# Residual and bias of two output sums: a float32 tile made by GpSimd and two transposes, in place of a bias product and four identity products

### What does this kernel compute?

```python
h = p @ tok_Wp.T + tok_bp                        # [16 images, 36 tokens, 192]
q, k, v = heads(h @ w_qkv)                       # 12 heads of 64, window of 65 positions
a = softmax(q @ k_window / 8) @ v_window
h = layernorm(h + a @ w_out + b_out)             # first sum with a residual
gate = softmax(top2(softmax(relu(h @ Wg1 + bg1) @ Wg2 + bg2)))
y = three_experts(h @ Wqk + bqk, h @ Wv + bv)    # causal attention; one with a convolution on q
h = layernorm(h + (y * gate) @ Wp + bp)          # second sum with a residual
```

### What was edited?

GpSimd forms h + bias in float32, in one tile `h_res` with features on the partitions, once per group and layer. Two transposes of TensorE per token tile put it into the PSUM sum, and open it. The bias product, the four identity products, the `rows` step on TensorE and the `br` step on ScalarE and VectorE are gone. The second transpose has 66 columns, the last two of them outside the 192 that are used.

```diff
 PE_ORDER:   ... qk 3, [-rows 0,-] s 3 ...
 ACT_ORDER:  ... cq 3, ex 2, [-br 0,-] cq 4 ...
 DVE_ORDER:  ... sh 2, [-br 0,-] pm 0 ...

+RES_COLS = DIM - 128 + 2
+        h_res = sb("h_res", [128, GROUPS, NCH, GT])
...
@@ gpsimd
-            pool.wait_ge(ld_bias, 16)
-            for layer, col in enumerate((B_OUT, B_FFN)):
-                for c, width in enumerate((128, 64)):
-                    nc.gpsimd.tensor_tensor(diag[:, layer, 128 * c:128 * c + width], ident[:, 0:width],
-                                            bias[:, col + c:col + c + 1].broadcast_to([128, width]),
-                                            ALU.mult).then_inc(diag_s, 1)
             for p in range(3, PAIRS):
                 pair_lo(p)
+            pool.wait_ge(ld_bias, 16)
+            for g in range(GROUPS):
+                residual_rows(g, h_lo_s, B_OUT)
             pool.wait_ge(wo_hi_s, 1)
             (wo_lo, then ffn_lo, as before)
+            for g in range(GROUPS):
+                residual_rows(g, h1_lo_s, B_FFN)
+            def residual_rows(g, lo_done, col):
+                pool.wait_ge(lo_done, NCH * g + NCH)
+                n = pool_sums[0]
+                pool_sums[0] += 1
+                for c in range(NCH):
+                    nc.gpsimd.tensor_tensor(h_res[:, g, c], hcols(h_hi, g, c).bitcast(F32),
+                                            bias[:, col + c:col + c + 1].broadcast_to([128, GT]), ALU.add).then_inc(biased, 1)
+                for c in range(NCH):
+                    pool.wait_ge(biased, NCH * n + c + 1)
+                    nc.gpsimd.tensor_tensor(h_res[:, g, c], h_res[:, g, c], hcols(h_lo, g, c).bitcast(F32),
+                                            ALU.add).then_inc(h_res_s, 1)
@@ TensorE
             def residual(b, g, t, layer):
-                rows = tile_rows(t)
-                pe.wait_ge(rows_s, 1)
-                nc.tensor.matmul(b[0:rows, 0:DIM], ones_r[:, 0:rows], rows_r[:, layer], start=True, stop=False,
-                                 skip_group_check=True)
-                for c, width in enumerate((128, 64)):
-                    for part in (h_hi, h_lo):
-                        nc.tensor.matmul(b[0:rows, 128 * c:128 * c + width], htile(part, c, g, t), ident_r[:, 0:width],
-                                         start=False, stop=False, skip_group_check=True)
+                rows, cols = tile_rows(t), tile_cols(t)
+                pe.wait_ge(h_res_s, NCH * (GROUPS * layer + g) + NCH)
+                for c, width in enumerate((128, RES_COLS)):
+                    nc.tensor.matmul(b[0:rows, 128 * c:128 * c + width], h_res[0:width, g, c, cols],
+                                     ident[0:width, 0:width], start=(c == 0), stop=False, is_transpose=True,
+                                     skip_group_check=True)
```

More of the change, by code:

```diff
@@ L86 @@
 em 0, em 1, em 2, em 3, em 4, em 5, em 6, qk 0, em 7, em 8, em 9, qk 1, s 0, v 0 0, s 1, em 10, em 11
-v 0 1, t 0, qk 2, v 0 2, s 2, t 1, qk 3, rows 0, s 3, pv 0, qk 4, v 1 0, t 2, qk 5, pv 1, s 4, v 1 1, pv 2
+v 0 1, t 0, qk 2, v 0 2, s 2, t 1, qk 3, s 3, pv 0, qk 4, v 1 0, t 2, qk 5, pv 1, s 4, v 1 1, pv 2
 s 5, v 1 2, t 3, qk 6, pv 3, t 4, qk 7, s 6, t 5, pv 4, s 7, qk 8, pv 5, outa 0 0, outb 0 0, t 6, s 8
@@ L98 @@
 xs 11, wq 2, ex 0, ex 1, cv 0 0, wq 3, wq 4, cv 0 1, cq 2, sp 0, cv 0 2, hh 1, wq 5, sp 1, cq 3, ex 2
-br 0, cq 4, oh 0, cv 1 0, wo 0, ex 3, oh 1, cq 5, sp 2, oh 2, ex 4, cv 1 1, cv 1 2, sp 3, cq 6, ex 5, sp 4
+cq 4, oh 0, cv 1 0, wo 0, ex 3, oh 1, cq 5, sp 2, oh 2, ex 4, cv 1 1, cv 1 2, sp 3, cq 6, ex 5, sp 4
 oh 3, cq 7, ex 6, oh 4, sp 5, cq 8, ex 7, oh 5, sp 6, rs 0 0, rs 0 1, wf 0, rs 0 2, ex 8, cq 9, oh 6, h1 0
@@ L107 @@
 xs 0, xs 1, xs 2, xs 3, xs 4, xs 5, xs 6, hl 0, xs 7, xs 8, xs 9, wv 0, im 0, xs 10, sh 0, xs 11, sh 1
-nm 0, nm 1, hl 1, sh 2, br 0, pm 0, nm 2, sh 3, ol 0, nm 3, ol 1, sh 4, sh 5, ol 2, nm 4, nm 5, sh 6, ol 3
+nm 0, nm 1, hl 1, sh 2, pm 0, nm 2, sh 3, ol 0, nm 3, ol 1, sh 4, sh 5, ol 2, nm 4, nm 5, sh 6, ol 3
 nm 6, ol 4, sh 7, ol 5, st 0 0, nm 7, ap 0 0, st 0 1, sh 8, ap 0 1, st 0 2, ap 0 2, nm 8, h1 0, ol 6, sh 9
@@ L232, in vit_tower @@
         h_hi_s, h_lo_s = sem("h_hi_s"), sem("h_lo_s")
-        diag_s, ident_s, rows_hi_s, rows_s = (sem(s) for s in ("diag_s", "ident_s", "rows_hi_s", "rows_s"))
+        h_res_s, biased = sem("h_res_s"), sem("biased")
         projected, summed = sem("projected"), sem("summed")
@@ L284, in vit_tower @@
                 plan(kind, (key, 1), (outs_d, key + 1))
-            elif kind == "rows":
-                plan(kind, key, (rows_s, 1))
             elif kind == "gate":
@@ L321, in piece_of @@
             return [n for n, ks in enumerate((X_PIECES, X_LATER)[g]) if ks.start <= k < ks.stop][0]
-        ZEROED = 8
+        ZEROED = 4
         block = ctx.enter_context(nc.Block())
@@ L356, in _ @@
             pool.memset(g1_t[:], 0.0).then_inc(zeroed, 1)
-            pool.memset(ones_r[:].bitcast(F32), 0.0).then_inc(zeroed, 1)
-            pool.memset(ones_f[:], 1.0).then_inc(zeroed, 1)
             pool.memset(k_t[:, :, :, TOK:KEYS], 0.0).then_inc(zeroed, 1)
             pool.memset(edges[:], 0.0).then_inc(zeroed, 1)
-            pool.wait_ge(zeroed, 5)
+            pool.wait_ge(zeroed, 3)
             pool.memset(g1_t[32:33], 1.0).then_inc(zeroed, 1)
-            pool.memset(ones_r[0:1].bitcast(F32), 1.0).then_inc(zeroed, 1)
-            pool.memset(ones_r[32:33].bitcast(F32), 1.0).then_inc(zeroed, 1)
             pool.wait_ge(zeroed, ZEROED)
@@ L377, in pair_lo @@
                 lo_part(wqk_lo[:, p], wqk_hi[:, p], wqk_f[:, p], qk_lo, 2 * p)
+            def residual_rows(g, lo_done, col):
[9 more added lines that the diff above has]
+                                            ALU.add).then_inc(h_res_s, 1)
+            pool_sums = [0]
             pair_lo(0)
@@ L488, in outputs_hi @@
                 nc.scalar.activation(dst, outp[n % 2][:, 0:GT], ACT.Copy).then_inc(o_hi_s, 1)
[L490 to L495, removed]
             def inverse_deviation(layer, g, t):
@@ L554, in _ @@
                     outputs_hi(*a)
-                elif kind == "br":
-                    bias_rows(*a)
                 elif kind in ("rs", "rs2"):
@@ L624, in position_mask @@
                                         ALU.add).then_inc(conv_b_s, 1)
[L626 to L629, removed]
             def shift_scores(n):
@@ L768, in _ @@
                     position_mask()
-                elif kind == "br":
-                    bias_rows_lo(*a)
                 elif kind == "sh":
@@ L957, in outputs @@
                 ins.then_inc(attended, 1)
[L959 to L963, removed]
-            def residual(b, g, t, layer):
-                rows = tile_rows(t)
-                pe.wait_ge(rows_s, 1)
-                nc.tensor.matmul(b[0:rows, 0:DIM], ones_r[:, 0:rows], rows_r[:, layer], start=True, stop=False,
-                                 skip_group_check=True)
-                for c, width in enumerate((128, 64)):
-                    for part in (h_hi, h_lo):
-                        nc.tensor.matmul(b[0:rows, 128 * c:128 * c + width], htile(part, c, g, t), ident_r[:, 0:width],
-                                         start=False, stop=False, skip_group_check=True)
+            def residual(b, g, t, layer):
+                rows, cols = tile_rows(t), tile_cols(t)
[4 more added lines that the diff above has]
+                                     skip_group_check=True)
             def add_pair(b, g, t, p):
```

### What does the profiler show before the change?

The page is one execution under the profiler, slowest core; times in us unless marked ns, Lnnn a source line. Parts: engine busy times, 40 slices in busy tenths (PEclk is TensorE's granted clock), DMA queues, the critical chain, the costliest instruction groups (busy, mean ns, idle before and its releaser), DMA issues.

```text
span 119.5 us, 3572 instructions
## 1 busy us (share of the span) xinstructions
PE 108.6 (91%) x1413; PEld 96.4 (81%) x1413; DVE 76.0 (64%) x232; ACT 71.7 (60%) x196; POOL 21.7 (18%) x33
## 2 busy tenths in 40 slices
PE   6989899999899999999999899999768999897940
PEld 4678899888699888989998798899768897785930
DVE  0464729650564556495876776876847688998581
ACT  4386965378928957854458676652364486447350
POOL 6004352653400740000007900000000000000000
PEclk9999999999999999999999999999999999999998
DMA  3999999200000000000000000000000000000102
GB/s 96 279 360 310 421 417 419 94 0 5 3 0 0 8 0 5 0 0 5 0 5 0 0 0 5 0 5 0 0 3 5 3 5 0 0 5 0 56 19 74
DMA packets 3675, 7.80 MB, mean 65 GB/s; under 512 B 844, under 2 KB 1996, under 8 KB 3532
## 3 DMA queue, kind: packets, MB, share of 16 engines
q1 hardware_dynamic: 3660, 7.59, 17.8%
HBM read 7.14 MB, written 0.44 MB: 63 GB/s over the span
## 4 chain that ended last, share of the span: by engine, by line
PE 56%; DVE 16%; ACT 11%; issue 6%; DMA 5%; SPq 4%; DVEq 0%; ACTq 0%
PE proj L852 8%; PE score L920 8%; PE outp L955 6%; DMA x_f<-x_t 5%; PE outp L819 4%; PE proj L837 3%; PE trans L934 3%; PE proj L841 2%; PE proj L838 2%; ACT pt_t L481 2%; PE proj L844 2%; PE proj L845 2%; PE proj L980 2%; DVE ln_st L673 2%; PE proj L985 2%
## 5 line engine op out<-in xcount | busy, mean ns | idle before, releaser
L481 ACT ACTIVATE pt_t<-trans,image_t 108x216 f32<-108x216 f32 (+1 forms) x48 | 16.6, 422 | 2.0 <-PE trans L934 1.9
L472 ACT ACTIVATE score<-d_t 128x296 f32<-128x296 f32 (+1 forms) x16 | 6.7, 420 | 11.0 <-DVE d_t L638 11.0
L920 PEld LDWEIGHTS score<-k_t,q_t 64*36 64x36 f32 x480 | 10.3, 111 | 3.5 <-issue 3.0
L920 PE MATMUL score<-k_t,q_t 64*36 64x37 f32 (+1 forms) x480 | 12.1, 196 | 0.5 <-ACT k_t L449 0.5
L647 DVE TENSOR_REDUCE sm_t<-score 128x8 f32<-128x288 f32 x16 | 7.2, 450 | 7.6 <-ACT score L472 7.4
L635 DVE TENSOR_REDUCE mx_t<-score 128x8 f32<-128x296 f32 (+1 forms) x16 | 7.3, 456 | 4.0 <-PE score L925 3.2
L980 PE MATMUL proj<-wo_hi,x_hi 128*108 128x192 f32 (+1 forms) x36 | 9.5, 264 | 0.0
L985 PE MATMUL proj<-wo_hi,x_lo 128*108 128x192 f32 (+1 forms) x36 | 9.2, 256 | 0.0
L982 PE MATMUL proj<-wo_lo,x_hi 128*108 128x192 f32 (+1 forms) x36 | 9.2, 255 | 0.0
L447 ACT ACTIVATE q_t<-proj 128x288 f32<-128x288 f32 x12 | 5.0, 415 | 6.1 <-PE proj L845 5.9
L502 ACT ACTIVATE ln_ln<-ln_mv,const 108x1 f32<-108x1 f32 (+1 forms) x12 | 3.5, 294 | 8.5 <-DVE ln_mv L676 8.4
(11 more groups left out here) (173 smaller groups left out, 332.5 us busy)
## 6 DMA issues: line engine op xcount, KB each, us to landing
ffn_f<-f_w SPq DMA_DIRECT2D x1, 1088.0 KB, 12.3
wqk_f<-w_qk SPq DMA_DIRECT2D x2, 512.0 KB, 8.4
x_f<-x_t SPq DMA_DIRECT2D x2, 432.0 KB, 6.3
wv_f<-w_v SPq DMA_DIRECT2D x1, 768.0 KB, 7.7
wo_f<-w_out SPq DMA_DIRECT2D x1, 768.0 KB, 9.9
x_f<-x_t SPq DMA_DIRECT2D x2, 288.0 KB, 4.5
tw_f<-tok_w SPq DMA_DIRECT2D x2, 256.0 KB, 4.3
wqk_f<-w_qk SPq DMA_DIRECT2D x2, 256.0 KB, 5.2
```

Of the source, the lines that this page charges most:

```text
L481: nc.scalar.activation(pt_t[:, n % 2, 0:tiles, :, i], trans[0:ROWS, 0:tiles, :, 0:TOK], ACT.Copy, scale=image_t[:, i:i + 1]).then_inc(spli ...
L920: ins = nc.tensor.matmul(s[64 * h:64 * h + TOK, im, 0:width], q, k_t[rows, n % QK_RING, im, 0:width], start=(kind == "attn" and im == 0), ...
```

### How long did it take before?

| | us |
|---|---|
| median of 3 runs | 120.57 (120.07 to 120.89) |
| profiled execution, its own time | 121.32 |
| span of its records | 119.50 |
| TensorE busy | 108.6 (91%) |
| VectorE busy | 76.0 (64%) |
| ScalarE busy | 71.7 (60%) |
| GpSimd busy | 21.7 (18%) |
| chain that ended last: TensorE, VectorE, ScalarE | 56%, 16%, 11% |

### Did it help?

Faster: a run takes 0.68% less time than it did.

The changed kernel takes 120.0 us in the median of 20 runs (119.39 to 122.23), against 120.58 us (120.07 to 120.89) for the kernel before. The ratio is 0.9932 with a 95% interval of 0.9917 to 0.9948, which is 0.82 us less (0.63 to 1.00). The prediction had said 118.3 us, 2.3 us less.

What follows compares the result with a forecast made beforehand. TensorE was taken to bound the kernel where the change acts, alternating with VectorE in the last 20 us. Savings of 1.3 (first sum), 0.6 (second) and 0.4 (bias product) made 2.3 us: 120.57 to 118.3 us, range 117.3 to 119.7.

Steps and rivals of the forecast that it cites:

- bias product and its copies gone: Bias rows' product on TensorE, 0.81 us in the records: only about 0.4 us comes back, as TensorE waited 0.35 behind it.
- first sum, six tiles: First layer's sum, where TensorE is full: all six tiles count, 6 x 0.22 = 1.3 us less.
- second sum, three tiles counted of six: Second layer's sum: three tiles on the chain, 0.6 us less; VectorE's layer norm work or the softmax ends the others' wait.
- no new wait: GpSimd's sixteen additions, 0.85 us each: first layer's nearly fit idle time, second's end 10 us or more before their sums.
- The cost of a tile: Each token tile on TensorE: two transposes, 0.115 us each, replace five products holding 0.59 or some 0.44; saves 0.2 to 0.3.
- the way to end slower: Transposes stall products 0.3 us per tile and additions slow VectorE: about 122 us; chance of over 1% slower 0.06.

### Why the prediction missed the size

The direction was right and the size was not: 2.3 us were forecast, 0.82 (0.63 to 1.00) came. The main cause: the saving on TensorE was counted at nine of twelve tiles, where the chain passes through six, and only the first sum gives anything that lasts, 0.97 us in the trace; the second sum's whole TensorE saving of 1.54 us brings 0.04. With the transposes in the first sum alone the kernel ran at 0.9927 (0.9901 to 0.9953) of the time before, with all of the change at 0.9932, and with them in the second sum alone at 0.9997 (0.9974 to 1.002).

Point by point, in distances between the same instructions in the traces:

| term | predicted | measured | between |
|---|---|---|---|
| bias product and its copies gone | 0.4 | 0.00 | the scores ahead of the product's place and those behind it: 3.56 us, then 3.56 |
| first sum, six tiles | 1.3 | 0.97 | those scores and the layer norm of the first sum's group 2: 50.93, then 49.96 |
| second sum, three tiles counted of six | 0.6 | 0.28 | that layer norm and the last six transposes: 31.91, then 31.63 with GpSimd's last additions started 10 us later, out of VectorE's way |
| GpSimd's additions: "no new wait" | 0 | -0.24 | the same: 31.63 with those additions later, 31.87 with them at their place |
| ahead of all these | 0 | 0.09 | the embedding and the scores ahead: 16.82, then 16.73 |
| sum in the trace | 2.3 | 1.10 | |
| outside the records | 0 | -0.26 | time less span: 1.79, then 2.05 |

- **The bias product.** It was counted at 0.4 us, though TensorE waited 0.35 us for ScalarE right behind it. With that step alone removed, the wait was 0.98 us: the scores start when ScalarE has copied k, with or without the product. A step ahead of a wait for another engine is worth nothing until that engine is earlier too. This step of the prediction failed.
- **The cost of a tile.** Transposes of 0.115 us each were forecast, 0.23 us a tile and 0.2 to 0.3 us saved. Measured are 0.17 us a tile on the chain, 0.31 behind another kind of step, and a mean saving of 3.17 / 12 = 0.26 us. This step held. By its own figures, 0.44 and 0.59 less 0.23, the saving is 0.21 to 0.36 us; the 0.44 is in the trace of the kernel before (at 110.71 us), but not in the rows named for it.
- **The first sum.** All six tiles were counted because TensorE was full from 50 to 62 us. This term came out at 0.97 us in place of 1.3. Only the first group's three tiles lie in that stretch; the second group's stand at 78 to 84 us. And a busy share of 100% does not mean that each tile's saving moves the end: in each group the chain leaves for the layer norm behind the second tile, before the third tile's residual (60.42 us, when the third tile had just begun at 60.22, and 83.76 against 83.84). TensorE saved 1.63 us over the six tiles. The four that count saved 1.28 of it (0.31, 0.31, 0.35 and 0.31), and 0.3 of that is lost on the way: in the last of them TensorE waits for VectorE's low part of the attention outputs: a product comes 0.24 us behind the one ahead of it in place of 0.10.
- **The second sum.** That half of the tiles would count was too much. TensorE saved 1.54 us, and 0.28 reached the last transposes even with GpSimd out of the way. In the first group none counts: TensorE arrives sooner and stands 0.59 us for VectorE, which goes from one instruction to the next. In the second group the chain passes through two tiles, which hold it 0.27 and 0.28 us less, and about half of that does not arrive: the largest piece goes to a wait for VectorE's low part of the outputs, 0.26 us between two products in place of 0.1.
- **"So I expect no new wait."** This is the step that turned a small gain of the second sum into almost none. It compared GpSimd's additions with GpSimd's idle time and with when their result is wanted. Both were right: they ended at 92.4 us and were wanted at 109. But while they ran, a VectorE product of 8 columns with both inputs in SBUF took 0.68 us in place of 0.17. Started 10 us later they held nothing up, and the last transposes came 0.24 us sooner. The slowing of VectorE's work stood in the prediction only as part of the way to end slower. The other part of it, transposes that stall the products behind them, did not come.
- **Outside the records.** The prediction had no term for it. In the changed kernel time less span is 0.26 us more than before. With the transposes in one sum alone it is 1.79 and 1.81 us, as before, and with the last additions started 10 us later 2.18; what takes it stays open.

The trace's 1.10 us less these 0.26 is 0.84, and 0.82 (0.63 to 1.00) was measured. The trace is one execution of each kernel, and the 0.09 us ahead of the change's first place can be chance. Moving the additions gave 0.24 us in the trace but nothing that could be seen in the time: 0.994 (0.9914 to 0.9966), as without the move, with 0.13 us more outside the records.

### What carries over to other kernels?

Cheaper work on the busiest engine is worth, stage by stage, only what the next wait for another engine lets through: here 3.2 us saved on TensorE's sums were worth 1.25 in the trace, before the price of the helper. Count the tiles that the chain passes through, not those of the stretch in which the engine is full. Work handed to GpSimd needs two checks beyond its idle time and its deadline: which VectorE instructions with two SBUF inputs run beside it, and whether one of them is on the chain; then start it by a semaphore that comes after them. To split a small gain by its parts, make each part alone, and measure distances in the traces from an instruction close ahead of the edit: input transfers moved the first products by up to 1.2 us between executions (11.25 to 12.46), and even behind them two executions differed by up to 0.17 us ahead of any edit to TensorE's work (16.64 to 16.82). Compare time less span too, which differed by 0.4 us between kernels here.

### What did the hardware show that was not expected?

- A VectorE product of two small SBUF tiles that came while GpSimd's addition ran ended with it, however short it is itself: 0.68 and 0.67 us in place of 0.17, in both kernels with GpSimd's additions at that place, and in none of the five where they were absent, ended earlier or came later. A one-column VectorE instruction with both inputs in SBUF did the same beside GpSimd's subtraction: 0.68 us from 31.73 in the changed kernel, where GpSimd's ended at 32.40, and 0.14 us in the kernel before, where GpSimd was idle. A VectorE reciprocal with one SBUF input, and a subtraction with one input in PSUM, ran beside the additions at their usual 0.20 and 0.46 us.
- GpSimd's addition of a bias column took 0.67 us for 288 columns, and that of two full tiles 0.81; two that follow each other overlap a little in the records (1.29 and 1.56 us). 0.85 each had been estimated from 0.72 us for 256 columns, and the first layer's eight took 5.6 us in place of 6.8.
- Here float32 transposes open a PSUM sum that reduced float32 products then add to, and the next product is not held up: 0.14 to 0.19 us from the first transpose to that product in eleven of the twelve tiles, the twelfth with other work between.
- In one execution the granted clock fell to 1.2 GHz in the last layer norm, after a microsecond in which TensorE had 0.06 us of work, and the last six transposes took 1.21 us in place of 0.70.
